# Gate logits of six stages moved into the tail of the stage before, with unread products in TensorE's waits

### What is the reference?

```python
x = x + gnn0(layernorm(x))       # three convolutions ("conv")
x = x + threshold_ffn(layernorm(x))   # softmax(x @ W_gate + b) less a threshold, 8 experts of 512x512
x = x + attention(layernorm(x))       # two layers
x = x + sinkhorn_ffn(layernorm(x))    # 8 Sinkhorn rounds on x @ gate_w, 8 experts
x = x + relations(layernorm(x))       # two layers; gate = sigmoid(x @ gate_w[r]), r = 0, 1
x = x + top2_ffn(layernorm(x))        # top 2 of x @ router_w, 8 experts of 512x64x512
x = x + isomorphism(layernorm(x))     # two linear layers on x + neighbours
x = x + lora_ffn(layernorm(x))        # softmax(x @ gate_w.T) less a threshold, 4 experts
```

### What was edited?

The logits of a tile are computed in the tail of the stage before, as soon as the tile's columns are in `XT`; each tile's four logit products are followed by four products of 256 bfloat16 columns into the unread half of bank 7. The next stage reads bank 7 at its start without a wait. Three heads (threshold, sinkhorn, lora) get 24 such unread products where the logits stood. The turned tiles now alternate between two banks instead of three, so a turn waits for the copy two tiles before.

```diff
+def keep_busy(pe, b, bank, n):
+    idle = b.ident[:, :].bitcast(BF16)
+    for _ in range(n):
+        pe.matmul(b.psum[:, bank, 256:512], idle[:, 0:128], idle, start=True, stop=True, skip_group_check=True)
...
-def logits_tensor(pe, b, S, weights, n):
-    for m in range(TILES):
-        last = accumulate(pe, b.psum[0:P, 7, m * n:(m + 1) * n],
-                          [(tile_of(b.XT, k, m), weights[:, k, :]) for k in range(K)])
-    last.then_inc(S["logits"], 1)
+def gate_logits(pe, b, S, gate, m, ready="pre_columns"):
+    if m == 0:
+        pe.wait_ge(gate.loaded, gate.loads)
+    pe.wait_ge(S[ready], m + 1)
+    accumulate(pe, b.psum[0:P, GATE_BANK, m * gate.n:(m + 1) * gate.n],
+               [(tile_of(b.XT, k, m), gate.weights[:, k, :]) for k in range(K)])
+    keep_busy(pe, b, GATE_BANK, 4)
...
 # threshold_gates_vector; the other readers of bank 7 likewise
-    dve.wait_ge(S["logits"], 1)
-    logits = b.psum[0:P, 7, 0:TILES * (E + 1)].rearrange("p (m e) -> p m e", m=TILES)
+    logits = b.psum[0:P, GATE_BANK, 0:TILES * (E + 1)].rearrange("p (m e) -> p m e", m=TILES)
...
 # conv, last layer
             if layer == 2:
-                input_turn(pe, b, S, 1, 7)
-                for m in range(2, TILES):
-                    pe.wait_ge(S["pre_columns"], m - 1)
-                    input_turn(pe, b, S, m, 6 + m % 2)
+                for m in range(1, TILES):
+                    if m >= 2:
+                        pe.wait_ge(S["pre_columns"], m - 1)
+                    input_turn(pe, b, S, m, 6 * (1 - m % 2))
+                    gate_logits(pe, b, S, next_gate, m - 1)
+                gate_logits(pe, b, S, next_gate, TILES - 1)
...
 # heads of ffn_threshold, ffn_sinkhorn (ffn_lora: bank 3)
-            logits_tensor(pe, b, S, gate, E + 1)
+            keep_busy(pe, b, EXPERT_BANKS - 1, 24)
...
 # heads of relations and ffn_top2
-            logits_tensor(pe, b, S, gate, 2)
...
 # attention, last layer
                 for m in range(TILES):
-                    if m >= 3:
-                        pe.wait_ge(S["pre_columns"], m - 2)
-                    input_turn(pe, b, S, m, 5 + m % 3)
+                    if m >= 2:
+                        pe.wait_ge(S["pre_columns"], m - 1)
+                    input_turn(pe, b, S, m, 5 + m % 2)
+                    if m >= 1:
+                        gate_logits(pe, b, S, next_gate, m - 1)
+                gate_logits(pe, b, S, next_gate, TILES - 1)
...
 # tail of ffn_sinkhorn (relations 1 and isomorphism alike)
         for m in (TILES - 2, TILES - 1):
-            pe.wait_ge(S["pre_columns"], m - 2)
+            pe.wait_ge(S["pre_columns"], m - 1)
             input_turn(pe, b, S, m, expert_turn_bank(m))
+            if next_gate and m == TILES - 2:
+                for done in range(m):
+                    gate_logits(pe, b, S, next_gate, done)
+        if next_gate:
+            for m in (TILES - 2, TILES - 1):
+                gate_logits(pe, b, S, next_gate, m)
...
 # tail of relations 0
                 for m in range(TILES):
                     pe.wait_ge(S["x_rows"], m + 1)
...
                     last.then_inc(S["x_turned"], 1)
+                    if m >= 1:
+                        gate_logits(pe, b, S, next_gate, m - 1, "x_columns")
+                gate_logits(pe, b, S, next_gate, TILES - 1, "x_columns")
```

More of the change, by code:

```diff
@@ L547, in load_lora, with conv @@
     return 7
-def conv(nc, b, t, layer, slot, loaded, loads, load_next):
+def conv(nc, b, t, layer, slot, loaded, loads, load_next, next_gate=None):
     S = Semaphores(nc, b.part)
@@ L789, in _ @@
             if layer == 2:
-                input_columns(act, b, S, lambda m: 6 + m % 2, 1)
+                input_columns(act, b, S, lambda m: 6 * (1 - m % 2), 1)
         @block.tensor
@@ L941, in threshold_gates_scalar, with __init__ @@
     act.activation(G["t"][:, :], G["lg"][:, :, E], ACT.Exp, scale=-1.0).then_inc(S["gate_exp"], 1)
-def logits_tensor(pe, b, S, weights, n):
-    for m in range(TILES):
-        last = accumulate(pe, b.psum[0:P, 7, m * n:(m + 1) * n],
-                          [(tile_of(b.XT, k, m), weights[:, k, :]) for k in range(K)])
-    last.then_inc(S["logits"], 1)
+class Gate:
+    def __init__(self, weights, n, loaded, loads):
+        self.weights, self.n, self.loaded, self.loads = weights, n, loaded, loads
+GATE_BANK = 7
+def gate_logits(pe, b, S, gate, m, ready="pre_columns"):
[5 more added lines that the diff above has]
+    keep_busy(pe, b, GATE_BANK, 4)
 def gate_buffers(b, E):
@@ L962, in expert_turn_bank @@
 def expert_turn_bank(m):
-    return EXPERT_BANKS + (m + 2) % 3
+    return EXPERT_BANKS + m % 2
 def experts_vector(dve, b, S, w, first, end, E, parked=None):
@@ L1038, in product, with experts_tensor @@
                                     for k in range(K) for px, pw in ((0, 0), (0, 1), (1, 0))])
-def experts_tensor(pe, b, S, W, first, end, E, parked=0, parts=None):
+def experts_tensor(pe, b, S, W, first, end, E, parked=0, parts=None, next_gate=None):
     for n in range(first, end):
@@ L1059, in experts_tensor @@
         if e == E - 1 and m >= 2:
+            if m >= 4:
+                pe.wait_ge(S["pre_columns"], m - 3)
             input_turn(pe, b, S, m - 2, expert_turn_bank(m - 2))
@@ L1083, in ffn_threshold @@
     W, V = b.W[slot], b.V[slot]
-    gate = b.U[slot][:, 0:K * (E + 1)].rearrange("p (k e) -> p k e", k=K)
     G = gate_buffers(b, E)
@@ L1176, in _, with ffn_sinkhorn @@
             experts_tensor(pe, b, S, W, 2 * TILES, E * TILES, E, parts=parts)
-def ffn_sinkhorn(nc, b, t, slot, loaded, loads, load_next):
+def ffn_sinkhorn(nc, b, t, slot, loaded, loads, load_next, next_gate):
     S = Semaphores(nc, b.part)
@@ L1187, in ffn_sinkhorn @@
     PS = b.psum
-    gate = b.U[slot][:, 0:K * E].rearrange("p (k e) -> p k e", k=K)
     T = b.sb("balanced", [P, TILES, E])
@@ L1222, in _ @@
             parts.split_x_low(dve, b, S)
-            dve.wait_ge(S["logits"], 1)
-            dve.tensor_scalar(T[:, :, :], PS[0:P, 7, 0:TILES * E].rearrange("p (m e) -> p m e", m=TILES), 1e-10, None,
+            dve.tensor_scalar(T[:, :, :], PS[0:P, GATE_BANK, 0:TILES * E].rearrange("p (m e) -> p m e", m=TILES), 1e-10, None,
                               ALU.max).then_inc(S["balanced"], 1)
@@ L1285, in _ @@
             pe.wait_ge(loaded, loads)
-            logits_tensor(pe, b, S, gate, E)
+            keep_busy(pe, b, EXPERT_BANKS - 1, 24)
             for i in range(ROUNDS):
@@ L1300, in _, with attention @@
             last.then_inc(S["picked_turned"], 1)
-            experts_tensor(pe, b, S, W, PARKED, E * TILES, E, PARKED, parts)
-def attention(nc, b, t, layer, slot, loaded, loads, load_next, C, edged):
+            experts_tensor(pe, b, S, W, PARKED, E * TILES, E, PARKED, parts, next_gate)
+def attention(nc, b, t, layer, slot, loaded, loads, load_next, C, edged, next_gate=None):
     S = Semaphores(nc, b.part)
@@ L1548, in _ @@
                     if step >= 4:
-                        input_column(act, b, S, step - 4, 5 + (step - 4) % 3)
+                        input_column(act, b, S, step - 4, 5 + (step - 4) % 2)
         @block.tensor
@@ L1663, in _, with relations @@
                 for m in range(TILES):
-                    if m >= 3:
-                        pe.wait_ge(S["pre_columns"], m - 2)
-                    input_turn(pe, b, S, m, 5 + m % 3)
-def relations(nc, b, t, layer, slot, loaded, loads, load_next, C2):
+                    if m >= 2:
[4 more added lines that the diff above has]
+                gate_logits(pe, b, S, next_gate, TILES - 1)
+def relations(nc, b, t, layer, slot, loaded, loads, load_next, C2, next_gate):
     S = Semaphores(nc, b.part)
@@ L1679, in relations @@
     bias = b.V[slot][0:P, 0:D]
-    gate = b.U[slot][:, 0:2 * K].rearrange("p (k r) -> p k r", k=K)
     g = b.sb("gates", [P, TILES, 2])
@@ L1729, in _ @@
         def _(act):
-            act.wait_ge(S["logits"], 1)
-            act.activation(g[:, :, :], PS[0:P, 7, 0:2 * TILES].rearrange("p (m r) -> p m r", m=TILES), ACT.Exp, scale=-1.0
+            act.activation(g[:, :, :], PS[0:P, GATE_BANK, 0:2 * TILES].rearrange("p (m r) -> p m r", m=TILES), ACT.Exp, scale=-1.0
                            ).then_inc(S["gate_exp"], 1)
@@ L1748, in _ @@
             else:
-                input_columns(act, b, S, lambda m: 5 + m % 3, 2)
+                input_columns(act, b, S, lambda m: 5 + m % 2, 2)
         @block.tensor
@@ L1781, in _ @@
                 if layer == 1 and m >= 2:
-                    input_turn(pe, b, S, m - 2, 5 + (m - 2) % 3)
+                    if m >= 4:
+                        pe.wait_ge(S["pre_columns"], m - 3)
+                    input_turn(pe, b, S, m - 2, 5 + m % 2)
             if layer == 1:
                 for m in (TILES - 2, TILES - 1):
-                    pe.wait_ge(S["pre_columns"], m - 2)
-                    input_turn(pe, b, S, m, 5 + m % 3)
+                    pe.wait_ge(S["pre_columns"], m - 1)
```

(28 more changed lines are left out.)

### Where does the old version spend its time?

One profiled execution on the slowest core, in us unless ns is written; L12 is line 12 of the kernel. 1 busy time (PEld: TensorE's weight loads), 2 busy tenths in 40 slices (PEclk: granted clock), 3 DMA queues, 4 the chain that ended last, 5 costly groups with the idle time before them and its releaser, 6 DMA issues. The chain is left out here.

```text
span 2034.5 us, 22762 instructions
## 1 busy us (share of the span) xinstructions
PE 1779.3 (87%) x8939; PEld 1215.9 (60%) x8939; DVE 923.3 (45%) x1835; ACT 476.6 (23%) x763; POOL 332.9 (16%) x196
## 2 busy tenths in 40 slices
PE   7898888289889889899889878877998999998897
PEld 5566555264464464478787666656785656544794
DVE  5676575454253653646425334545732111347410
ACT  0221122204104104121226324613201111022220
POOL 1121111200100000033124122413220000213030
PEclk9999999599999999989899989986998989889999
DMA  7989988720020020032200020001304010102110
GB/s 174 198 178 208 211 177 184 256 96 0 28 102 1 22 83 0 0 118 95 98 1 1 1 84 1 2 1 42 109 1 125 4 52 1 47 0 89 36 48 25
DMA packets 38483, 147.45 MB, mean 72 GB/s; under 512 B 4906, under 2 KB 5790, under 8 KB 35216
## 3 DMA queue, kind: packets, MB, share of 16 engines
q1 hardware_dynamic: 37692, 137.39, 25.3%
q0 software_dynamic: 576, 7.32, 1.1%
q10 hardware_dynamic: 130, 1.57, 0.2%
HBM read 136.11 MB, written 10.17 MB: 72 GB/s over the span
## 5 line engine op out<-in xcount | busy, mean ns | idle before, releaser
L330 PE MATMUL PS<-hot_src,hot_dst 125*125 125x512 bf16 (+9 forms) x1760 | 237.3, 297 | 27.7 <-DVE hot_src L236 27.7
L330 PEld LDWEIGHTS PS<-hot_src,hot_dst 125*125 125x125 bf16 x1760 | 190.2, 141 | 78.5 <-DVE hot_src L236 32.1
L1030 POOL TENSOR_TENSOR part_w_low<-all_W,part_w_high 128x2048 fp32r<-128x2048 f32 x22 | 103.6, 4715 | 393.7 <-ACT part_w_high L1025 393.7
L60 PE MATMUL PS<-part_w_high,part_x_high 128*128 128x512 f32 (+1 forms) x400 | 153.8, 384 | 5.0 <-DVE all_X L981 2.3
L60 PE MATMUL PS<-part_w_low,part_x_high 128*128 128x512 f32 (+1 forms) x400 | 151.9, 380 | 0.0
L804 PE MATMUL PS<-all_CT,art_weights_and_weighted 125*128 125x313 f32 x480 | 139.1, 453 | 14.2 <-DVE part_h_columns L713 10.8
L60 PE MATMUL PS<-part_w_high,part_x_low 128*128 128x512 f32 (+1 forms) x400 | 151.1, 378 | 0.0
L804 PEld LDWEIGHTS PS<-all_CT,art_weights_and_weighted 125*128 125x128 f32 x480 | 96.7, 203 | 55.4 <-DVE part_h_columns L713 12.3
L234 DVE TENSOR_SCALAR hot_dst<-iota,ids 125x625 bf16<-125x625 f16 x160 | 98.7, 617 | 66.4 <-PE PS L330 65.9
L60 PE MATMUL PS<-all_W,part_h_columns 128*125 128x512 f32 x240 | 108.6, 608 | 5.9 <-DVE part_h_columns L713 5.9
L60 PE MATMUL PS<-all_W,part_hidden_columns 128*125 128x512 f32 x240 | 105.0, 592 | 0.0
(11 more groups left out here) (359 smaller groups left out, 2917.9 us busy)
## 6 DMA issues: line engine op xcount, KB each, us to landing
all_W<-in_L_gnn_basis SPq DMA_DIRECT2D x16, 3840.0 KB, 28.7
all_W<-in_L_gnn_mw SPq DMA_DIRECT2D x6, 2048.0 KB, 13.3
all_W<-in_L_ffn_W_exp SPq DMA_DIRECT2D x8, 1024.0 KB, 5.5
all_W<-in_L_ffn_experts SPq DMA_DIRECT2D x8, 1024.0 KB, 5.5
all_W<-in_lora_fc SPq DMA_DIRECT2D x8, 1024.0 KB, 9.1
mixed_dram<-mixed POOLq DMA_DIRECT2D x2, 2048.0 KB, 20.4
all_W<-mixed_dram SPq DMA_DIRECT2D x2, 2048.0 KB, 13.6
part_cw<-in_L_gnn_cw SPq DMA_DIRECT2D x3, 1024.0 KB
```

What stands on the lines that cost most here:

```text
L60: last = pe.matmul(out, lhsT, rhs, start=(n == 0), stop=(n == len(pairs) - 1))
L330: last = pe.matmul(flat[0:P, at:end], hot_dst[:, slot, m * P:(m + 1) * P], hot_src[:, slot, at - m * NODES:end - m * NODES], start=(j == 0 ...
L1030: pool.tensor_tensor(self.w[1][:, e % 2, :], W[:, (e % 4) * K * D:(e % 4 + 1) * K * D], self.w[0][:, e % 2, :].bitcast(F32), ALU.subtract) ...
```

### How fast was the old version?

| | us |
|---|---|
| median of three runs | 2033.16 |
| lowest and highest | 2029.98, 2036.12 |
| the profiled execution | 2036.44 |
| its span in the trace | 2034.5 |
| TensorE (PE) busy | 1779.3 (87%) |
| VectorE (DVE) busy | 923.3 (45%) |
| ScalarE (ACT) busy | 476.6 (23%) |
| GpSimd (POOL) busy | 332.9 (16%) |

### What happened to the run time?

Change in run time: +0.51%.

The changed kernel takes 2043.17 us, median of seven runs (2034.44 to 2048.04); the kernel before took 2033.16 us in seven runs beside them (2020.12 to 2036.12). The ratio is 1.0051 with a 95% interval of 1.0026 to 1.0076: the change makes the kernel slower, by some 10 us. The profiled execution took 2048.04 us, the longest of the seven.

The account below looks back on a forecast made before the run. TensorE was taken to bound the kernel almost everywhere. Tails +18.2, direct heads -16.8, their clock -4, expert heads' clock -3, sinkhorn's sums -2 gave -7.6 us; with 1.5 lost at waits, -6: 2027 us, range 2017 to 2042.

Parts of the forecast that it names:

- these three tails at full clock: Tails of attention, sinkhorn, relations 0: a tile's logits 0.85 us, four unread products about 0.43; delays 1.1, 4.1, 4.5 us.
- gains lost at waits: Whole kernel: of the summed gain of 7.6 us, some 1.5 us were expected to be lost at waits.
- the strongest way to the other side: Tails: logits and four products do not hold the clock, each grows 3 us more, near 2045 us; slower had chance 0.18.
- Heads that wait for something else: Threshold, sinkhorn, lora and first relation heads: other work releases their products, so a shorter head gains nothing.
- sinkhorn's column sums: Sinkhorn's head: these sums no longer precede its first product, a gain of 2 us.
- The 24 unread products: Heads of threshold, sinkhorn and lora: TensorE idles again after them, so a clock gain of only 1 us each.
- The two direct heads: Second relation stage and top-2: long products follow the logits directly, so each head loses 8.4 us.
- the forecast 2 us of clock: Direct heads, second relation stage and top-2: products no longer start behind slow logits, 2 us each gained.
- The other tails: Tails taking the logits of threshold, top-2 and lora: delays of 1.4, 3 and 4.1 us.

### Why was the prediction wrong?

The prediction was 2027 us, faster by 6 us, in a range of 2017 to 2042; it is 2043.17 us, slower by 10 us.

**The main cause: the tails of attention, sinkhorn and relations 0, most of which ran at half clock.** (A tail is the end of a stage, from the last turns of tiles on; relations 0 and 1 are the first and the second relation stage.) The logits and unread products that were moved into these three made them 25.4 us longer (7.7, 6.2 and 11.5 us in the trace), and the heads of the next stages gave back 1.9, 0 and 8.3 us. With only these three moves undone the kernel took 2027.6 us instead of 2043.2 us, and was faster than before (ratio 0.9976, 0.9961 to 0.9991).

**The step that failed: these three tails at full clock.** The prediction took 0.85 us for a tile's logits and 0.43 us for four unread products, and estimated from that a delay of 1.1 us in attention's tail, 4.1 in sinkhorn's and 4.5 in relations 0's, 9.7 us in all. Both durations are right at full clock (0.80 and 0.43 us for top-2's logits). But in these tails the granted clock was 0.50 or fell to it, and a tile took 1.54 + 0.81 us. Some 11 to 12 of the 15 tiles were slow: an estimate of 11.5 x (2.35 - 1.23) = 13 us, and the slow turns between them add to that. The term was off by 25.4 - 9.7 = 15.7 us, nearly the whole distance of 16 us from the forecast to the measured time; the errors of the other terms, 2.3 us or less each, largely cancel (they are told below, but for 1.5 us that the prediction allowed for gains lost at waits). At full clock the delays had been sized well: with twelve unread products instead of four the tails of sinkhorn and relations 0 ran at 1.00 and grew by 7.4 and 10.2 us. Less the eight extra products (an estimate of 0.87 us a tile, 4.3 us a tail) that leaves 3.1 and 5.9 us, 9.0 together, where 8.6 were forecast and 17.7 measured.

The prediction did name this as the strongest way to the other side, with 2045 us, but gave slower only 0.18. That the time came near 2045 is in part luck: it had all six tails growing by 3 us more, and three grew by 15.7 us more together while the other three grew by 1.6 us less than forecast. The risk should have had a greater chance. In the trace of the kernel before, TensorE waited 7.56 us for the rows of the first tile that it turns for `XT` in attention's tail, and the last turns of that tail ran at 0.50:

```profile
1380.65 1.10 PE L387 MATMUL PS<-all_ident,all_XN 125*128 125x125 f32 x4 [7.56 <-DVE all_XN L374]
```

```profile
1389.50:1391.50 2.00, 1.90 (x8) 1.54 (x8) 0.55 (x1) 0.61 (x2) 0.00 (x0) 0.50 0.00 0
```

It also ran every head of logits, 8.4 us without a pause, at 0.50 to 0.51: TensorE did not leave half clock there while it issued only these narrow products (2 to 9 columns).

The Trainium skill says in "TensorE: Matmul & The Clock Gate", section "What's actually happening", that the throttled state is the default, and that activity releases it. By that rule attention's tail had to start slow behind its wait, and the trace agrees (in the changed kernel a wait of 6.85 us, then 0.50). But TensorE then counts as busy for 14.46 of 14.50 us, and the clock stayed at 0.50: to be busy in this sense was not enough here, and the measurement decides.

**The unread products are no remedy here.** With them left out in all six tails the kernel took 2034.9 us, 8 us less than with them, and the three slow tails had grown by 14.4 us instead of 25.4: some 11 us of the growth go with the unread products, which ran at half clock in most of these tiles and did not raise it. Raised to twelve a tile in the three slow tails, they held the clock there at 0.96 to 1.00 but for attention's first two tiles, and the kernel took 2049.2 us. With twelve, the three tails were 27.8 us longer than before, nearly all at full clock, as against 25.4 us mostly at half clock; sinkhorn's and relations 1's own work behind them was 2.6 and 2.2 us shorter than in the changed kernel. This is from the fastest of five executions. So the full clock cures nothing here when it has to be bought: what is issued to keep it costs at least as much as it gives.

**Heads that wait for something else.** That threshold, sinkhorn, lora and relations 0 gain nothing from a shorter head was right. In the changed kernel the first expert product of threshold waited 6.34 us for GpSimd's split of the weights, that of sinkhorn 2.93 and that of lora 6.29 us. The products with the relation counts waited 12.76 us for their DMA, which was issued 13.3 us later and landed 13.3 us later. That sinkhorn's column sums no longer hold up the first product gave 1.9 us, 2 were forecast. The 24 unread products at the heads of threshold, sinkhorn and lora were to give 1 us each: they end 4 to 6 us before the first product, and the clock in the 2.5 to 4 us behind it was 0.50, 0.50 and 0.55. Only the threshold stage was shorter, by 0.7 us.

**The two direct heads.** 8.4 us each was right (8.3 and 8.4 us measured). Top-2 also got the forecast 2 us of clock back: moved alone, it shortened the way from the stage's start to the one-hot turns by 10.5 us, the tail before it grew by 2.3, and the kernel was 8.6 us faster (2023.6 against 2032.2 us). Relations 1 got none, as its products started at half clock behind the slow tail; where twelve unread products had held that tail's clock, they started at 1.00 and the stage took 2.2 us less.

**The other tails.** For the tails that took the logits of threshold, top-2 and lora, 1.4, 3 and 4.1 us were forecast; 1.5, 2.3 and 3.1 us were measured, with their logits at 1.00. (Between the starts of isomorphism and lora the changed kernel's trace has 5.6 us more than before. The other 2.5 us lie inside isomorphism, where the granted clock fell once to 0.67 in code that is the same; with the moves of sinkhorn and of both relation stages undone that stage took 2.6 us more than before in all, tail included.)

What stays open is why sinkhorn's tail lost the clock at its third tile, where isomorphism's, with the same order of turns, logits and unread products, kept it. The tail with top-2's logits kept it in three traces, and fell to half at its third tile in the trace of the kernel with twelve unread products in three other tails, though its own code was the same there.

### What carries over to other kernels?

Before a wait is removed from the head of a stage, look for what else releases the long work behind it. Here two of six heads were direct, and moving one alone gave 8.6 us; moving all six lost 10. Work that moves into a tail is priced at the clock which the tail has: narrow products in a stretch where TensorE had been waiting ran at half clock, for nearly twice the estimate, and an unread product that is to hold the clock has to be counted as work too.

### What did the runs show of the hardware?

In attention's tail TensorE was busy nearly without a gap, and still at half clock, for 14.5 us (changed kernel, 1386.4 to 1400.9 us: busy 14.46 us, clock 0.50): narrow logits with four unread products of 256 columns per tile did not raise it. With twelve per tile the clock was 0.50 over the first two tiles and 0.96 behind them.

The clock also falls or holds after one and the same wait. In the middle of the first convolution TensorE waits 3.60 us for VectorE, in code that the change does not touch. Windows that begin shortly before the end of that wait, of the kernel before and of the changed one:

```profile
431.00:441.00 10.00, 8.76 (x27) 6.06 (x28) 9.01 (x8) 0.00 (x0) 0.00 (x0) 0.83 0.00 0
```

```profile
437.50:447.50 10.00, 8.32 (x32) 6.01 (x33) 9.76 (x8) 0.00 (x0) 0.00 (x0) 1.00 0.00 0
```

Clock 0.83 before, 1.00 after, and each of the first two convolutions was 3 us shorter in the changed kernel's trace. Of six traces two show 0.83 in both convolutions and four show 1.00. The two are those of the kernels that keep threshold's logits at its head (the kernel before, and the one with top-2's logits alone moved). Whether the build decides it, or the moment, six traces cannot tell, so differences of 3 to 6 us in one trace are not read as an effect of an edit here; the 6.5 us by which the first convolution began later in the changed kernel's trace are such a difference too.
